# An eight-core CIN kernel: VectorE's field turns moved to the front, first weights in three aligned loads, five trial matmuls

## The chip, the cores and the metric

The kernel runs on all 8 cores of one Trainium2 chip, each with its own 128 of the 1024 batch rows; the cores exchange nothing. The metric is the device time of the slowest core, in microseconds. TensorE is called PE, VectorE DVE, ScalarE ACT, GpSimd POOL and SyncE (which issues all DMAs here) SP.

## The reference

A two-layer compressed interaction network. For each batch row, `x` is 32 fields by 64.

```
hidden = x
for (w, b) in ((w0, b0), (w1, b1)):
    z = einsum('bhd,bfd->bhfd', hidden, x).reshape(B, H * 32, 64)
    y = relu(einsum('bcd,oc->bod', z, w) + b)          # 128 outputs
    layer 1: hidden, direct = y[:, :64], y[:, 64:]
    layer 2: direct = y
    finals.append(direct)
return concatenate(finals, axis=1).sum(-1)             # 64 + 128 sums for each batch row
```

## The kernel before

A core's 128 rows are 16 chunks of 512 columns (8 rows by 64). Products of two fields stand on the partitions. A *tile* is one DVE product of 128 x 512; two tiles make a *step* (`PAIR = 2`). Layer 1 of a chunk has two steps (the products of unlike fields; the pair weights are added in advance, `folded_w1`) and one small matmul for the squares. Layer 2 has eight steps: steps 0 to 3 take the hidden rows as they are (`hidden_ps`), 4 to 7 take them swapped (`swapped_ps`). The other factor is `x_rot`, the fields turned by 1 to 8 places, eight tiles in four groups.

The order of all steps is written out in `STEPS`: first the two layer-1 steps of chunk 0, then sixteen rounds; round r has the two layer-1 steps of chunk r+1 (places 0 and 1) and the eight layer-2 steps of chunk r (places 2 to 9). Every engine walks this list in order. This text calls the steps n0, n1 (chunk 0, layer 1), n2, n3 (chunk 1, layer 1), n4 to n11 (chunk 0, layer 2), n12 to n21 (round 1) and n22 on (round 2).

For a step of kind N, DVE writes `z` (L776) and PE multiplies it as plain fp32 (L464, two trace records for each tile). For kind P, DVE writes `z`, ACT rounds it to `zh` (L534), POOL subtracts to `zl` (L309), and PE does three matmuls of a tile: `zh` by high and low weights (L474), and three steps later `zl` by high weights (L485). Kind V is like P with the subtraction on DVE. The ring of `z`, `zh`, `zl` has 6 slots. Round 0 has the kinds NNNPNPNNNP, so n5 and n7 are the first that need ACT and POOL.

The start matters here. SP issues, in this order: `x_base`, `x_row` of chunk 0, the first weights `w_first` in two loads (`load_w1(0)`, `load_w1(1)`, L326), `x_row` of chunk 1, two groups of `x_rot` of chunk 1 (`load_rot(1, 0)`, `load_rot(1, 1)`, L330), layer-2 weights, and others; after `swap(0)`, which waits for the first `hidden`, it issues the last quarter of the layer-2 weights and then `load_rot(2, 0)`, which n12 needs. The `x_rot` of chunk 0 alone isn't loaded: DVE makes it from `x_base` by eight shuffles, two for each group, in `turn(g)` (L784). POOL folds the two halves of `w_first` (L705), subtracts the first square (L684), and makes the low part of the squares' weights (L715). ACT copies `row_ps` (L611), squares (L617, L620), rounds `wq` (L644) and `w1h` (L647), and then writes `hidden_ps` (L553) and `hidden` (L560) of chunk 0. The two products n0 and n1 need only turns 0 and 1, n6 needs turn 2, n7 turn 3. PE begins with `WARM` trial matmuls of a tile of zeros (L509, two trace records each), whose result nobody reads. It then does n0, n1, the squares of chunk 0 (L501), n2, n3, and so on.

The rows of `w_first` in HBM are `FIRST_W` = 1282 floats, or 5128 bytes, apart; the two loads take columns 0 to 511 and 512 to 1281.

Of the kernel before, what the change touches and what calls it, by code (L numbers as in the profile page):

```python
# [27 lines left out]
P = 128  # L28
# [9 lines left out]
PAIR = 2  # L38
T1 = 4
# [42 lines left out]
LOW_LAG_DVE, LOW_LAG_POOL = 1, 3  # L82
LOW_LAG = {DVE: LOW_LAG_DVE, POOL: LOW_LAG_POOL}

WARM = 7

HALF_W1 = PAIR * SIZE
W1_AT = (0, 2 * HALF_W1)
SQ_AT, BIAS_AT = 4 * HALF_W1, 4 * HALF_W1 + 2 * SIZE  # L90
FIRST_W = BIAS_AT + 2

class Step:
# [86 lines left out]
def build(nc, x_rots, x_rows, x_own, x_first, w_first, w2, out_direct, out_top):  # L181
    with ExitStack() as ctx:
        def sb(name, shape, dt=F32):
            return ctx.enter_context(nc.sbuf_tensor(name, shape, dt))
# [4 lines left out]
        def sem(name):  # L189
            return ctx.enter_context(nc.semaphore(name))  # L190
# [16 lines left out]
        direct, top = sb("direct", [P, C // 2]), sb("top", [P, C])  # L207
        sum_direct = sb("sum_direct", [P, CORE_BATCH // 2])
        sum_top = sb("sum_top", [P, CORE_BATCH])
        raw_w1 = sb("raw_w1", [P, -(-FIRST_W // 64) * 64])  # L210
        folded_w1 = sb("folded_w1", [P, T1, SIZE])
        w1h, w1l = sb("w1h", [P, T1, SIZE], F32R), sb("w1l", [P, T1, SIZE], F32R)
        wq = sb("wq", [SQ_ROWS, 2, SIZE], F32R)
# [8 lines left out]
        z_ps = ps("z_ps", [P, PAIR * C])  # L222

        s_zeros = sem("s_zeros")
        s_w1 = [sem(f"s_w1_{i}") for i in range(2)]
        s_w2 = [sem(f"s_w2_{i}") for i in range(4)]
        s_folded = sem("s_folded")
        s_w1high = sem("s_w1high")
# [47 lines left out]
        def slot(step):  # L276
            return step.n % RING
# [34 lines left out]
        def sums_of_first(chunk):  # L312

            return y2[:, chunk, :] if chunk == 1 else y1[:, :]
# [4 lines left out]
        def _(sp):  # L319
            def load_row(chunk):  # L320
                row = x_rows[bass.ds(chunk * P, P), :] if chunk else x_first[:, C:2 * C]
                sp.dma_start(x_row[:, chunk % XBUF, :], row).then_inc(s_row[chunk % XBUF], 16)

            def load_w1(i):
                at = slice(W1_AT[i], FIRST_W if i else W1_AT[1])
                sp.dma_start(raw_w1[:, at], w_first[:, at]).then_inc(s_w1[i], 16)  # L326

            def load_rot(chunk, g):
                to = x_rot[:, chunk % XBUF, g * PAIR:(g + 1) * PAIR, :].rearrange("p t c -> p (t c)")
                sp.dma_start(to, x_rots[bass.ds((chunk * GROUPS + g) * P, P), :]).then_inc(s_rot[chunk % XBUF][g], 16)  # L330
# [60 lines left out]
            load_row(0)  # L391
            load_w1(0)
            load_w1(1)
            load_row(1)
            load_rot(1, 0)
            load_rot(1, 1)
# [31 lines left out]
        def _(pe):  # L428
# [78 lines left out]
            nothing = bass.AP(none.tensor, none.offset, [none.ap[0], [0, C // SIZE], [1, SIZE]])  # L507
            for _ in range(WARM):
                pe.matmul(y2[:, Y2BUF - 1, :], zeros[:, :], nothing, start=True, stop=True)  # L509
# [13 lines left out]
        def _(act):  # L523
# [19 lines left out]
            def relu_hidden(chunk):  # L543
                y = sums_of_first(chunk)
                summed(1, chunk)

                if not chunk:
                    act.wait_ge(s_w1[1], 16)
                elif chunk < HALVED:
                    act.wait_ge(s_prod, hidden_half_done(chunk - 1))  # L550
                if chunk < HALVED:
                    for half in range(2):
                        act.activation(hidden_ps[half * HID:(half + 1) * HID, :], y[0:HID, :],  # L553
                                       ACT.Relu, bias=bias_of(1, slice(0, HID))).then_inc(s_hidden_ps, 1)

                wait(act, s_swapped, 48 * chunk)
                if chunk > HALVED:
                    act.wait_ge(s_doubled, 16 * (chunk - HALVED))
                    act.wait_ge(s_hidden_ps, hiddens(chunk - 1))
                act.activation(hidden[0:HID, :], y[0:HID, :], ACT.Relu, bias=bias_of(1, slice(0, HID)))\  # L560
                   .then_inc(s_hidden, 1)
# [17 lines left out]
            def hidden_half_done(chunk):  # L579
                return next(s.n + 1 for s in STEPS if (s.layer, s.chunk, s.k) == (2, chunk, HIDDEN_HALF - 1))  # L580
# [59 lines left out]

            copy_row(0)
            square_alone(0)
            act.wait_ge(s_w1[1], 16)
            act.activation(wq[:, :, :].rearrange("p s o -> p (s o)"), raw_w1[0:SQ_ROWS, SQ_AT:BIAS_AT],  # L644
                           ACT.Copy).then_inc(s_wqhigh, 1)
            act.wait_ge(s_folded, 2)
# [85 lines left out]
        @block.vector  # L732
        def _(dve):
            def z_free(step):

                if step.kind == DVE:
                    wait(dve, s_low[DVE], count(step.n, DVE))
                elif step.n >= RING:
                    used = STEPS[step.n - RING]
                    if used.kind == NATIVE:  # L740
                        dve.wait_ge(s_mmhigh, used.n + 1)
                    elif used.kind == POOL:
                        dve.wait_ge(s_low[POOL], count(used.n + 1, POOL))

            def factors_there(step):
                b, g = step.chunk % XBUF, step.group()
                if step.layer == 1:
                    dve.wait_ge(s_row_ps, step.chunk + 1)
                if step.layer == 2 and step.k == 0:
                    dve.wait_ge(s_hidden_ps, hiddens(step.chunk))  # L750
                if step.layer == 2 and step.k == HIDDEN_HALF:
                    dve.wait_ge(s_swapped_ps, step.chunk + 1)
                if step.layer == 1 or step.k in range(T1 // PAIR, HIDDEN_HALF):
                    if step.chunk or g >= TURNED:
                        dve.wait_ge(s_rot[b][g], rots_loaded(step.chunk, g))
                    else:
                        dve.wait_ge(s_turned, (g + 1) * PAIR)

            def product(step):
                together = [step, STEPS[step.n + 1]] if joined(step) else [step]  # L760
                for s in together:
                    z_free(s)
                    factors_there(s)
                b, g, tiles = step.chunk % XBUF, step.group(), PAIR * len(together)
                if step.layer == 1:
                    at = row_ps[:, :]
                else:
                    at = hidden_ps[:, :] if step.k < HIDDEN_HALF else swapped_ps[:, :]

                factor = bass.AP(at.tensor, at.offset, [at.ap[0], [0, tiles], [1, C]])  # L770
                if step.kind == DVE:
                    to = z_ps[:, :].rearrange("p (t c) -> p t c", c=C)
                else:
                    to = z[:, slot(step):slot(step) + len(together), :]
                    to = to.rearrange("p s (t c) -> p (s t) c", c=C)
                dve.tensor_tensor(to, factor, x_rot[:, b, g * PAIR:g * PAIR + tiles, :],  # L776
                                  ALU.mult).then_inc(s_prod, len(together))

            def turn(g):

                if g == 0:
                    dve.wait_ge(s_base, 16)
                for t in range(g * PAIR, (g + 1) * PAIR):
                    dve.stream_shuffle(x_rot[:, 0, t, :], x_base[:, :],  # L784
                                       [(i + 1 + t) % QUAD for i in range(QUAD)]).then_inc(s_turned, 1)

            def sum_direct_of(chunk):

                dve.wait_ge(s_direct, 2 * (chunk + 1))
                n = BPC // 2  # L790
                dve.tensor_reduce(sum_direct[:, chunk * n:(chunk + 1) * n],
                                  direct[:, :].rearrange("p (b d) -> p b d", d=DIM), AX_X, ALU.add)\
                   .then_inc(s_sum_direct, 1)

            def sum_last_top(chunk):

                dve.wait_ge(s_top, 1)
                dve.tensor_reduce(sum_top[:, chunk * BPC:(chunk + 1) * BPC],  # L798
                                  top[:, :].rearrange("p (b d) -> p b d", d=DIM), AX_X, ALU.add)\
                   .then_inc(s_sum_top, BPC)  # L800

            turn(0)
            product(STEPS[0])
            turn(1)

            product(STEPS[1])

            turn(2)
            for step in STEPS[T1 // PAIR:]:
                if step.n == 3 * T1 // PAIR:  # L810
                    turn(3)
                if not follows(step):
                    product(step)
                behind = STEPS[step.n - SUB_LAG]
                if behind.kind == DVE:
                    subtract(dve, behind)
                if step.round == 0 and step.at == len(ORDER) // 2:
                    sum_direct_of(0)
                if step.at == SUM_DIRECT_AT and step.round > 0:
                    sum_direct_of(step.round)  # L820
            for behind in STEPS[-SUB_LAG:]:
                if behind.kind == DVE:
                    subtract(dve, behind)
            sum_last_top(NCHUNK - 1)
# [57 lines left out]
```

## Time and profile before

| | us |
|---|---|
| median of 3 runs (lowest, highest) | 275.96 (255.33, 276.12) |
| the profiled execution | 254.79 |
| its span on the slowest core, core 0 | 253.0 |
| spans of the eight cores | 251.2 (core 7) to 253.0; core 4 has 252.6, core 5 253.0 |
| busy PE, DVE, POOL, ACT on core 0 | 247.8, 232.4, 227.1, 219.4 |

The span runs from a core's first instruction to its last; the time has 1.8 us more around it. Busy times of PE count overlapping matmuls by modelled ends, so that PE's idle time is read from its weight loads. Where two records of a queue follow each other, the distance of their starts is the cost of one.

### The profile page before, as it was taken

How to read it: one execution, taken by the hardware profiler on the slowest of the kernel's cores; microseconds unless marked ns; L12 is line 12 of the kernel's file. 1: busy time of each engine (PE TensorE's matmuls, PEld its weight loads, DVE VectorE, ACT ScalarE, POOL GpSimd, SP SyncE). 2: the span in 40 equal slices, each digit the busy share in tenths (PEclk: the TensorE clock that was granted, in tenths of full speed). 3: DMA queues.
4: the chain of work that ended last, by engine and by line, in shares of the span. 5: the costliest groups of instructions: out<-in, count | busy, mean ns of one | idle time of the engine just before them, and what ended most of it. 6: DMA issues, size and time to landing. Idle time of an engine off the chain costs nothing.

```text
span 253.0 us, 3446 instructions; the slowest of 8 cores (251.2 to 253.0 us)
## 1 busy us (share of the span) xinstructions
PE 247.8 (98%) x914; PEld 172.0 (68%) x914; DVE 232.4 (92%) x226; ACT 219.4 (87%) x481; POOL 227.1 (90%) x108
## 2 busy tenths in 40 slices
PE   8999999999999999999999999999999999999994
PEld 3444566777777876776777777786777777786662
DVE  2889999799999998999999999999999999996991
ACT  2678979899898999899997989979998998978872
POOL 0659999999969999999999999995999999998890
PEclk9999999999999999999999999999999999999999
DMA  5979887979768695888849697696968777612000
GB/s 154 309 181 209 266 223 224 265 209 205 223 178 246 138 248 167 201 266 157 263 103 279 191 227 216 113 291 158 267 162 241 196 203 220 164 68 65 5 0 10
DMA packets 18644, 47.52 MB, mean 188 GB/s; under 512 B 3200, under 2 KB 3328, under 8 KB 18624
## 3 DMA queue, kind: packets, MB, share of 16 engines
q1 hardware_dynamic: 18624, 47.30, 69.6%
q14 instruction: 13, 0.11, 0.2%
q8 instruction: 7, 0.11, 0.2%
HBM read 38.54 MB, written 0.10 MB: 153 GB/s over the span
## 4 chain that ended last, share of the span: by engine, by line
PE 88%; ACT 4%; issue 3%; DVE 2%; POOL 2%; ACTq 0%; DVEq 0%; POOLq 0%
PE y L474 41%; PE y L464 21%; PE y L485 21%; PE y L509 4%; ACT zh L534 2%; DVE z L776 1%; PE y L501 1%; POOL zl L309 1%; ACT top L595 1%; ACT hidden_ps L553 1%; POOL w2l L698 0%; DVE z_ps L776 0%; ACT direct L575 0%; ACT top L603 0%; DVE sum_top L798 0%
## 5 line engine op out<-in xcount | busy, mean ns | idle before, releaser
L309 POOL TENSOR_TENSOR zl<-z,zh 128x1024 fp32r<-128x1024 f32 x89 | 211.0, 2410 | 8.7 <-ACT zh L534 8.4
L534 ACT ACTIVATE zh<-z 128x1024 fp32r<-128x1024 f32 x89 | 94.3, 1071 | 9.9 <-DVE z L776 9.6
L474 PE MATMUL y<-zh,w2h 128*128 128x512 f32 x188 | 83.6, 445 | 0.4 <-POOL w2l L698 0.4
L474 PE MATMUL y<-zh,w2l 128*128 128x512 f32 x188 | 73.6, 392 | 0.0
L776 DVE TENSOR_TENSOR z<-swapped_ps,x_rot 128x1024 f32<-128x1024 f32 x56 | 66.0, 1218 | 0.0
L464 PE MATMUL y<-z,raw_w 128*128 128x512 f32 x136 | 63.8, 592 | 0.0
L776 DVE TENSOR_TENSOR z<-hidden_ps,x_rot 128x1024 f32<-128x1024 f32 x52 | 62.5, 1217 | 1.3 <-ACT hidden_ps L553 0.7
L485 PE MATMUL y<-zl,w2h 128*128 128x512 f32 x188 | 55.9, 397 | 0.0
L474 PEld LDWEIGHTS y<-zh,w2h 128*128 128x128 f32 x188 | 35.3, 188 | 15.5 <-issue 6.8
L309 DVE TENSOR_TENSOR zl<-z_ps,zh 128x1024 fp32r<-128x1024 f32 x33 | 40.2, 1218 | 3.7 <-ACT zh L534 3.7
L474 PEld LDWEIGHTS y<-zh,w2l 128*128 128x128 f32 x188 | 35.4, 188 | 12.0 <-issue 5.5
L485 PEld LDWEIGHTS y<-zl,w2h 128*128 128x128 f32 x188 | 35.2, 188 | 9.4 <-issue 1.4
L464 PEld LDWEIGHTS y<-z,raw_w 128*128 128x128 f32 x136 | 25.6, 189 | 20.1 <-issue 17.5
L534 ACT ACTIVATE zh<-z_ps 128x1024 fp32r<-128x1024 f32 x33 | 34.2, 1038 | 3.9 <-DVE z_ps L776 3.5
L595 ACT ACTIVATE top<-y,raw_w 128x64 f32<-128x64 f32 x120 | 36.2, 324 | 0.3
L595 ACT ACTIVATION_READ_ACCUMULATOR top<-y,raw_w 128x1 f32 x120 | 25.9, 216 | 0.0
L776 DVE TENSOR_TENSOR z<-row_ps,x_rot 128x1024 f32<-128x1024 f32 x19 | 23.2, 1219 | 2.2 <-ACT row_ps L611 0.9
L474 PE MATMUL y<-zh,w1h 128*128 128x512 f32 x56 | 23.6, 422 | 0.3 <-ACT zh L534 0.3
L474 PE MATMUL y<-zh,w1l 128*128 128x512 f32 x56 | 21.9, 391 | 0.0
L776 DVE TENSOR_TENSOR z_ps<-hidden_ps,x_rot 128x1024 f32<-128x1024 f32 x12 | 14.7, 1226 | 2.5 <-ACT hidden_ps L567 2.4
L776 DVE TENSOR_TENSOR z_ps<-row_ps,x_rot 128x1024 f32<-128x1024 f32 x13 | 16.0, 1227 | 0.1
L575 ACT ACTIVATE direct<-y,raw_w 64x256 f32<-64x256 f32 x32 | 15.1, 471 | 0.8
(40 smaller groups left out, 174.8 us busy)
## 6 DMA issues: line engine op xcount, KB each, us to landing
x_rot<-x_rots SPq DMA_DIRECT2D x60, 512.0 KB, 8.2
x_row<-x_rows SPq DMA_DIRECT2D x15, 256.0 KB, 3.8
swapped<-hidden SPq DMA_DIRECT2D x32, 64.0 KB, 2.1
swapped<-hidden SPq DMA_DIRECT2D x16, 128.0 KB, 2.4
sq_parts<-sq_high SPq DMA_DIRECT2D x28, 64.0 KB, 2.0
hidden<-hidden SPq DMA_DIRECT2D x13, 128.0 KB, 2.6
raw_w<-w SPq DMA_DIRECT2D x4, 256.0 KB, 9.9
sq_parts<-sq_low SPq DMA_DIRECT2D x14, 64.0 KB, 1.9
```

The costliest lines, as they stand in the source:

```text
L309: eng.tensor_tensor(zl[:, slot(step), :], from_z, zh[:, slot(step), :].bitcast(F32), ALU.subtract).then_inc(s_low[step.kind], 1)
L464: mm = pe.matmul(y, w[:, step.k * PAIR + j, :], z[:, slot(step), j * C:(j + 1) * C], start=step.first() and j == 0, stop=step.layer == 2 a ...
L474: mm = pe.matmul(y, w[:, step.k * PAIR + j, :], zh[:, slot(step), j * C:(j + 1) * C], start=step.first() and j == 0 and w is wh, stop=Fals ...
L485: mm = pe.matmul(sums_of(step), wh[:, step.k * PAIR + j, :], zl[:, slot(step), j * C:(j + 1) * C], start=False, stop=step.layer == 2 and s ...
L501: pe.matmul(sums_of_first(chunk), wq[:, int(chunk >= SQ_ALONE), :], sq_parts[:, chunk % SQ_BUF, :], start=False, stop=True, skip_group_che ...
L509: pe.matmul(y2[:, Y2BUF - 1, :], zeros[:, :], nothing, start=True, stop=True)
L534: act.activation(zh[:, slot(step), :], from_z, ACT.Copy).then_inc(s_high, 1)
L553: act.activation(hidden_ps[half * HID:(half + 1) * HID, :], y[0:HID, :], ACT.Relu, bias=bias_of(1, slice(0, HID))).then_inc(s_hidden_ps, 1)
L575: act.activation(direct[half * HID:(half + 1) * HID, :], y[HID:P, half * C // 2:(half + 1) * C // 2], ACT.Relu, bias=bias_of(1, slice(HID, ...
L595: act.activation(top[:, cols], y2[:, chunk % Y2BUF, cols], ACT.Relu, bias=bias_of(2, slice(0, P)), accum_out=sum_top[:, n:n + 1]).then_inc ...
L776: dve.tensor_tensor(to, factor, x_rot[:, b, g * PAIR:g * PAIR + tiles, :], ALU.mult).then_inc(s_prod, len(together))
```

## The change

DVE does turns 0 and 1 ahead of its first product and turns 2 and 3 ahead of round 0, where turn 1 stood between the products n0 and n1 and turn 3 stood in the middle of round 0. PE does five trial matmuls instead of seven. The first weights come in three loads, of columns 0 to 511, 512 to 1023, and 1024 to 1281 (the squares' weights and the biases), each with a semaphore of its own; POOL's folds wait for the first and the second, and ACT waits for the third where it waited for the second. The rows of `w_first` in HBM are padded with zeros to `FIRST_ROW` = 1344 floats, or 5376 bytes.

```diff
-WARM = 7
+WARM = 5
...
+FIRST_ROW = -(-FIRST_W // 64) * 64
...
-        s_w1 = [sem(f"s_w1_{i}") for i in range(2)]
+        s_w1 = [sem(f"s_w1_{i}") for i in range(3)]
...
             def load_w1(i):
-                at = slice(W1_AT[i], FIRST_W if i else W1_AT[1])
+                at = slice(*(*W1_AT, SQ_AT, FIRST_W)[i:i + 2])
                 sp.dma_start(raw_w1[:, at], w_first[:, at]).then_inc(s_w1[i], 16)
...
             load_w1(1)
+            load_w1(2)
...
-            act.wait_ge(s_w1[1], 16)
+            act.wait_ge(s_w1[2], 16)
...
             turn(0)
+            turn(1)
             product(STEPS[0])
-            turn(1)
-
             product(STEPS[1])
-
             turn(2)
+            turn(3)
             for step in STEPS[T1 // PAIR:]:
-                if step.n == 3 * T1 // PAIR:
-                    turn(3)
                 if not follows(step):
                     product(step)
...
-    shared = {"w_first": np.concatenate([*halves, wsq, bias], axis=1), "w2": w2}
+    blank = np.zeros((P, FIRST_ROW - FIRST_W), w0.dtype)
+    shared = {"w_first": np.concatenate([*halves, wsq, bias, blank], axis=1), "w2": w2}
```

## Rows read from the trace of the kernel before

**Rows 1.** Span and granted clock of the slowest core

```profile
core 0: 253.0 us, clock 1.000
```

**Rows 2.** Timeline of PE's weight loads, core 0: start, us, engine, operation [idle before]

```profile
8.32 0.19 PEld L509 LDWEIGHTS y<-zeros 128*128 128x128 f32 x1 [0.24 <-issue]
...
22.98 0.19 PEld L474 LDWEIGHTS y<-zh,w2h 128*128 128x128 f32 x1 [0.87 <-issue]
...
45.70 0.19 PEld L474 LDWEIGHTS y<-zh,w1h 128*128 128x128 f32 x1 [0.67 <-issue]
...
236.11 0.19 PEld L474 LDWEIGHTS y<-zh,w2h 128*128 128x128 f32 x1 [0.17 <-issue]
```

**Rows 3.** Timeline of PE's matmuls, core 0

```profile
13.75 0.47 PE L501 MATMUL y<-sq_parts,wq 96*128 96x512 f32 x1
14.64 3.70 PE L464 MATMUL y<-z,folded_w 128*128 128x512 f32 x8 [0.41 <-DVE z L776]
```

**Rows 4.** Timeline of DVE, core 0

```profile
3.43 0.72 DVE L784 STREAM_SHUFFLE x_rot<-x_base 128x512 f32<-128x512 f32 x1
...
5.30 1.23 DVE L776 TENSOR_TENSOR z<-row_ps,x_rot 128x1024 f32<-128x1024 f32 x1 [0.52 <-ACT row_ps L611]
...
13.36 2.49 DVE L776 TENSOR_TENSOR z<-row_ps,x_rot 128x1024 f32<-128x1024 f32 x2 [2.94 <-DMA x_rot<-x_rots]
15.77 2.35 DVE L776 TENSOR_TENSOR z<-hidden_ps,x_rot 128x1024 f32<-128x1024 f32 x2
18.04 0.01 DVE L784 LOAD_MASK_SELECT x_rot<-x_base  x1
...
19.30 2.35 DVE L776 TENSOR_TENSOR z<-hidden_ps,x_rot 128x1024 f32<-128x1024 f32 x2
...
26.41 1.23 DVE L776 TENSOR_TENSOR z<-row_ps,x_rot 128x1024 f32<-128x1024 f32 x1
```

**Rows 5.** Timeline of POOL, core 0

```profile
7.84 0.73 POOL L705 TENSOR_TENSOR folded_w<-raw_w 128x256 f32<-128x256 f32 x1 [6.90 <-DMA raw_w<-w_first]
10.85 0.72 POOL L705 TENSOR_TENSOR folded_w<-raw_w 128x256 f32<-128x256 f32 x1 [2.28 <-DMA raw_w<-w_first]
19.28 2.39 POOL L309 TENSOR_TENSOR zl<-z,zh 128x1024 fp32r<-128x1024 f32 x1 [1.17 <-ACT zh L534]
27.99 1.29 POOL L690 TENSOR_TENSOR sq_low<-sq,sq_high 128x512 fp32r<-128x512 f32 x1 [0.24 <-ACT sq_high L633]
```

**Rows 6.** Timeline of ACT, core 0

```profile
14.31 1.33 ACT L553 ACTIVATE hidden_ps<-y,raw_w 64x512 f32<-64x512 f32 x2 [0.52 <-issue]
...
21.69 1.06 ACT L534 ACTIVATE zh<-z 128x1024 fp32r<-128x1024 f32 x1 [0.82 <-DVE z L776]
...
35.72 1.32 ACT L553 ACTIVATE hidden_ps<-y,raw_w 64x512 f32<-64x512 f32 x2
```

**Rows 7.** Timelines: core 4 (last trial, n2, n4), core 7 (n4), core 5 (n12)

```profile
9.26 0.19 PEld L509 LDWEIGHTS y<-zeros 128*128 128x128 f32 x1 [0.24 <-issue]
...
12.03 2.57 DVE L776 TENSOR_TENSOR z<-row_ps,x_rot 128x1024 f32<-128x1024 f32 x2 [1.69 <-DMA x_rot<-x_rots]
15.40 2.36 DVE L776 TENSOR_TENSOR z<-hidden_ps,x_rot 128x1024 f32<-128x1024 f32 x2 [0.80 <-ACT hidden_ps L553]
...
14.02 2.36 DVE L776 TENSOR_TENSOR z<-hidden_ps,x_rot 128x1024 f32<-128x1024 f32 x2
...
26.30 1.23 DVE L776 TENSOR_TENSOR z<-row_ps,x_rot 128x1024 f32<-128x1024 f32 x1 [0.28 <-DMA x_rot<-x_rots]
```

**Rows 8.** Windows, core 0: stretch, us; at the end clock, DMA share, GB/s

```profile
3.00:7.50 4.50, 4.50 (x10) 1.86 (x9) 3.55 (x9) 1.67 (x3) 0.00 (x0) 1.00 0.93 209
...
9.50:13.50 4.00, 3.43 (x8) 1.06 (x6) 1.06 (x4) 2.31 (x5) 2.51 (x3) 1.00 0.94 226
```

**Rows 9.** DMA issue of `load_rot(2, 0)` on core 0, issued at 18.80, KB, us to landing

```profile
x_rot<-x_rots SPq DMA_DIRECT2D x1, 512.0 KB, 6.4
```

**Rows 10.** Timeline of PE's weight loads, core 2

```profile
13.79 0.30 PEld L464 LDWEIGHTS y<-z,folded_w 128*128 128x128 f32 x2 [1.78 <-DVE z L776]
```

More of the change, by code:

```diff
@@ L209, in build @@
         sum_top = sb("sum_top", [P, CORE_BATCH])
-        raw_w1 = sb("raw_w1", [P, -(-FIRST_W // 64) * 64])
+        raw_w1 = sb("raw_w1", [P, FIRST_ROW])
         folded_w1 = sb("folded_w1", [P, T1, SIZE])
@@ L642, in _ @@
             square_alone(0)
-            act.wait_ge(s_w1[1], 16)
+            act.wait_ge(s_w1[2], 16)
             act.activation(wq[:, :, :].rearrange("p s o -> p (s o)"), raw_w1[0:SQ_ROWS, SQ_AT:BIAS_AT],
```

## The prediction

> **What bounds the kernel now.** I read the spans first, then PE's weight loads in time, then the other engines at the places where PE stops. The slowest core is core 0 with 253.0 us at the full clock [rows 1]. The time of the profiled execution is 254.79, so 1.8 us lie around the span. PE's weight loads are to be read for idle time: 0.24 between two loads is the normal distance in fp32 work, more is a wait. After 22.98 there is one real wait, 0.67 at 45.70, and from there to 236 none [rows 2]. So PE is full for about 190 us, and none of the edits touches that work. The change can gain only by letting this full stretch begin earlier, or by closing the two waits ahead of it.
>
> What sets the beginning is seen on DVE. Its product n2 starts at 13.36 after 2.94 of waiting for `x_rot`, n3 follows, and n4 starts at 15.77 right behind [rows 4]. PE takes n2 at 14.64, as its product is done [rows 3], and `hidden_ps` is ready at 14.31 + 1.33 = 15.64, just before n4 asks for it [rows 6]. So on core 0 the landing of `load_rot(1, 0)` holds the start, and the chain of the squares and `hidden_ps` is 0.13 behind it. The eight cores are an experiment of their own: core 0 has n4 at 15.77 and ends at 253.0 (237.2 later), core 4 15.40 and 252.6 (237.2), core 7 14.02 and 251.2 (237.2) [rows 4, 7]. A microsecond at n4 is a microsecond at the end. On core 4 n4 waited 0.80 for `hidden_ps`, not for `x_rot`.
>
> **The change part by part.**
>
> *Five trials.* Two trials are four records of 0.43, or 1.72. On core 0 the last trial loads at 8.32 and n0 can load 0.43 later, at 8.75 [rows 2]; the fold that n0 needs ends at 7.84 + 0.73 = 8.57 [rows 5]. With five trials PE is free at 7.03, so n0 begins about 0.2 earlier, and n1 waits for the second fold as before (10.85 + 0.72 = 11.57). Nothing of that reaches n4 on core 0. On core 4 the last trial loads only at 9.26 [rows 7], n0 at 9.69, and its eight records, the squares and `hidden_ps` stand in a row behind that, up to n4 at 15.40. Here up to 1.72 would go, but n3 becomes the next limit: n2 at 12.03 plus 2.4 is 14.45, so core 4 gains about 0.9. It isn't the slowest core, so this helps the time only when a late trial stage would have been the slowest.
>
> *Turns ahead of the products.* A turn is 19.30 - 18.04 = 1.26 [rows 4]. With two turns first, n0's product starts at 3.43 + 2 x 1.26 + 0.2 = 6.15 and not at 5.30. It ends at 7.3, before the fold at 8.57, so that delay is covered by the fold; without that cover it would cost 0.85. n1's product ends near 8.5, ahead of 9.1 before, and turns 2 and 3 run to 11.0. DVE then still waits for `x_rot` until 13.36. The cover of the two turns is thus 2.3 us on core 0; where it is gone (`x_rot` early), the turn costs up to 0.3, since DVE's whole list ahead of n2 takes 4 x 1.26 + 2 x 1.2 + 0.2 = 7.6 from the landing of `x_base`.
>
> *Turn 3 out of round 0.* DVE has no idle time from 13.36 to n12 at 26.41 and beyond [rows 4]. Taking 1.26 out there moves n6 from 19.30 to 18.1 and all products behind it. What follows that? First, ACT's rounding of n7 waited 0.82 for DVE [rows 6]; it comes 0.82 earlier, and PE's wait at 22.98 closes. Its real cost isn't 0.87 but the distance of matmul starts over that of the same pattern elsewhere, 0.33. Second, POOL: from 19.28 it works without a pause to 27.75, and its start hangs on n5, which the turn doesn't precede. It gains only the 0.24 at 27.99 [rows 5]. Third, ACT's `hidden_ps` of round 1 at 35.72 [rows 6] stood behind a rounding; now it stands behind PE's squares, which end at 35.5 and come 0.33 earlier: 0.5 in all. ACT is busy from there to the matmul at 45.70, so that wait shrinks too, and PE's full stretch begins about 0.5 earlier. The two PE waits together are 0.33 + 0.42, so the most that this part can give is 0.8, the least 0. I take 0.5, of the 1.26.
>
> *Three aligned loads.* The bytes ahead of the rotations stay the same; SP issues one more DMA, 0.47 later for all that follow. What `x_rot` gains or loses isn't in the trace. Against: 0.45 later, if the queue weren't backed up. For: the same rotations landed in time for n2 at 12.03 on core 4 and not at 13.36 [rows 4, 7], so 1.3 is the most. While `w_first` came in, from 3.0 to 7.5, the queue moved 209 GB/s at a busy share of 0.93; from 9.5 to 13.5, with only aligned rows under way, 226 at 0.94 [rows 8]. That is 8% of some 3 us: I take 0.2, nearest to that row. The second fold no longer waits for the squares' columns, a third of the second load, perhaps 0.6 earlier. It shortens the chain to `hidden_ps`, where ACT's own list (0.42 for `wq`, `w1h`, the row and two squares, 3.0 in all from the last load) is next; this chain was second on core 0 and gives nothing there.
>
> The Trainium skill has a rule for this load: by "DMA: Bandwidth & Descriptors", section "How a descriptor splits into AXI transactions", a descriptor that doesn't start at a multiple of 256 bytes is fetched from the boundary below and pays a transaction more. Rows 5128 bytes apart break this, rows 5376 bytes apart (21 x 256) don't, so a 2048-byte piece would need 8 transactions and not 9, an estimate of 11% of these loads, or 0.35 us in place of 0.2. By that rule the sum would be 0.15 lower.
>
> **The sum** on core 0: 0 for the trials, 0 for the turns ahead, 0.5 for turn 3, 0.2 for the loads: 254.79 - 0.7 = 254.1. The likeliest case's own range takes the bounds: at the good end 1.3 for the landing, where another core at n4 = 14.9 would then be the slowest (0.85), and 0.8 behind it: 253.1; at the bad end no gain behind n4, and the 0.5 by which the lowest run shown (255.33) stands over the profiled one: 255.4. To the median of the runs the profiled execution stands 21 us lower: of three runs two lie at 276. Nothing in the change bears on what sets these two levels, and I can't say where a median of a few runs falls; so the range reaches up to 276.2.
>
> **The rivals.**
>
> *The next rotations take the wait's place.* With DVE 1.26 earlier, n12 wants `load_rot(2, 0)` at 25.15. On core 0 it was issued at 18.80 and took 6.4 [rows 9], so it is there at 25.2; on core 5, where DVE waited 0.28, at 26.2 [rows 7]. If it lands as late as that, n12 stays where it was and only PE's wait at 22.98 closes, given back at 45.70: 254.8. For it: core 5 is one of the two slowest. Against: PE asks for n12 only at 31.0, and its issue hangs on `hidden`, which comes no later. 0.2.
>
> *The head shrinks on all cores.* If the landing of the first rotations moves by the full 1.3, the sum is 254.79 - 0.85 - 0.5 = 253.4. For: the other cores had it. Against: core 0 may just be last in a shared memory whatever the row pitch. 0.2.
>
> *Slower: the clock falls between the trials and n0.* PE would be idle from 7.03 to 8.6 on core 0. If it then ran n0 and n1 at 1.2 GHz, where trials stand 0.86 apart and not 0.43, the eight records would end at 8.6 + 6.9 = 15.5, the squares come at 15.6 in place of 13.75 [rows 3], and `hidden_ps` is ready 1.9 later, at 17.5. n4 moves from 15.77 to 17.5: 254.79 + 1.75 - 0.5 = 256.0. It decides as soon as n0 and n1 run at half speed. Against: on core 2 PE loaded nothing for 1.78 at 13.79 [rows 10], and loads behind stood 0.43 apart. But more work lay before that. 0.07.
>
> *The change does nothing to the time:* core 0's wait for `x_rot` stays, and the half microsecond drowns in what x landing times do from run to run. 254.8. 0.13.
>
> **How the numbers follow.** The forecast has 0.4 (254.1), the rivals 0.2 (254.8), 0.2 (253.4), 0.07 (256.0) and 0.13 (254.8). All lie within 1% of the profiled time; 2%, about what a measurement of this kernel can tell from no change, is 5.1 us. Only an effect that I name nowhere leads beyond: faster 0.03, slower 0.02, same 0.95. The range from 253.1 holds all cases.
>
> **What would show it.** Right: DVE's eight shuffles all before n2; n6 directly behind n5 on DVE; PE's wait ahead of n7 gone; n4 to the end of the span 236.7 on most cores where it was 237.2; late-trial cores with n4 under 15.0. The rotations' landing on the slowest core tells the loads' part. Wrong: a new wait of DVE for `x_rot` at n12, n0 and n1 with loads 0.86 apart, or n4 to the end unchanged. The prediction fails most easily on the landing of the first rotations, which decides the slowest core and which I could only bound.

## The result, and the profile after

The changed kernel took 275.87 us in the median of 4 executions (275.53 to 290.55); the kernel before, run beside it, 265.64 (255.22 to 276.12, 4 executions). The ratio taken by the measurement is 1.0799, 95% interval 1.0753 to 1.0846: 8% slower, where no change was forecast. The profiled execution took 275.83. Executions of one kernel differ in the clock that single cores are granted, and this ratio sets executions of the kernel before in which all eight cores had the full clock against a changed kernel that had no such execution.

The spans show at once that the loss isn't spread over the cores. First column the core, then its span and mean granted clock, changed kernel:

```profile
core 0: 251.1 us, clock 0.999
core 1: 253.0 us, clock 1.000
core 2: 273.9 us, clock 0.890
core 3: 273.6 us, clock 0.890
core 4: 251.7 us, clock 1.000
core 5: 252.8 us, clock 1.000
core 6: 274.0 us, clock 0.890
core 7: 274.0 us, clock 0.890
```

Four cores end as they did before [rows 1]. Two pairs of neighbours, 2 and 3, 6 and 7, end 21 us later at a lower clock. Windows of core 6 show when; after each engine's busy time stand granted clock, DMA share and GB/s:

```profile
8.00:12.00 4.00, 3.93 (x9) 1.63 (x9) 2.92 (x9) 2.53 (x5) 3.64 (x5) 1.00 1.01 290
12.00:12.50 0.50, 0.00 (x0) 0.00 (x0) 0.38 (x1) 0.42 (x1) 0.50 (x2) 0.92 0.89 193
12.50:13.40 0.90, 0.00 (x1) 0.00 (x1) 0.87 (x2) 0.88 (x3) 0.90 (x1) 0.81 0.99 191
...
20.00:170.00 150.00, 150.00 (x492) 107.44 (x491) 128.18 (x117) 121.88 (x263) 127.19 (x58) 0.81 0.68 186
170.00:250.00 80.00, 80.00 (x314) 59.19 (x313) 76.17 (x71) 70.57 (x156) 74.14 (x33) 0.99 0.67 181
```

The clock goes to 0.81 between 12.0 and 12.5, with no PE work in that window, stays there until a little after 172, and comes back under the same load. From 30 to 160 core 6 issues 433 matmul records; in the kernel before the same core issues 506:

```profile
30.00:160.00 130.00, 129.74 (x506) 94.74 (x505) 126.42 (x117) 120.59 (x273) 127.33 (x56) 1.00 0.72 208
```

```profile
30.00:160.00 130.00, 130.00 (x433) 94.50 (x432) 110.69 (x101) 103.48 (x224) 108.41 (x48) 0.81 0.66 181
```

The first row is before, the second after. PE is busy in every moment of the second, DVE and POOL are less busy than before: they wait for PE. 14% fewer records over some 160 us are about 23 us of work, and the spans differ by 21.6 (252.4 before): the low clock is the whole loss.

The start itself changed as the edits say. PE's weight loads of core 7, where the last trial loads at 7.05 and n0 at 7.79, and of core 0:

```profile
10.91 0.19 PEld L504 LDWEIGHTS y<-sq_parts,wq 96*128 96x128 f32 x1 [0.24 <-issue]
13.42 0.34 PEld L467 LDWEIGHTS y<-z,folded_w 128*128 128x128 f32 x2 [2.31 <-DVE z L779]
```

```profile
11.29 0.19 PEld L504 LDWEIGHTS y<-sq_parts,wq 96*128 96x128 f32 x1 [0.36 <-issue]
12.80 0.30 PEld L467 LDWEIGHTS y<-z,folded_w 128*128 128x128 f32 x2 [1.33 <-DVE z L779]
```

On core 0 the squares' load was at 13.72 and n2's at 14.64 before. Now n0 and n1 are done by about 11.2 on nearly all cores, and PE waits 0.5 to 2.3 ahead of n2. In the kernel before this wait was 0.24 to 0.73 on seven cores and 1.78 on one [rows 10]. So two things stand out: a longer wait ahead of n2, and a lower clock that sets in during that wait.

On the four cores at the full clock DVE shows what became of turn 3. Core 1:

```profile
14.24 4.61 DVE L779 TENSOR_TENSOR z<-hidden_ps,x_rot 128x1024 f32<-128x1024 f32 x4
18.76 0.41 DVE L794 TENSOR_REDUCE sum_direct<-direct 128x4 f32<-128x256 f32 x1
21.38 4.62 DVE L779 TENSOR_TENSOR z<-swapped_ps,x_rot 128x1024 f32<-128x1024 f32 x4 [2.21 <-ACT swapped_ps L590]
```

n4 to n7 run in one piece, where turn 3 had stood in the middle [rows 4], but n8 then waits 2.21 for `swapped_ps`. ACT, asked for it, waits for the swap's DMA, and behind that wait stands its rounding of n7, for which PE waits in turn:

```profile
20.67 0.60 ACT L590 ACTIVATE swapped_ps<-swapped 128x512 f32<-128x512 f32 x1 [1.67 <-DMA swapped<-hidden]
...
21.73 1.04 ACT L537 ACTIVATE zh<-z 128x1024 fp32r<-128x1024 f32 x1
...
22.91 0.47 PE L477 MATMUL y<-zh,w2h 128*128 128x512 f32 x1 [1.41 <-ACT zh L537]
```

From n4's start to the end this core took 238.8 and core 5 took 238.5, cores 0 and 4 took 237.1 and 237.2; before it was 237.2 on six cores, 237.5 and 237.7 on the others.

### The profile page after: what moved, and what is told of

Its sections match the earlier page's. It is cut to its first block, busy times and chain, and to the rows that moved or that the text cites. A ratio compares the mean times of both kernels' runs of the same rounds, so it can differ in the third digit from the quotient of the medians.

```text
span 274.0 us, 3439 instructions; the slowest of 8 cores (251.1 to 274.0 us)
## 1 busy us (share of the span) xinstructions
PE 267.8 (98%) x910; PEld 187.5 (68%) x910; DVE 234.6 (86%) x226; ACT 219.4 (80%) x481; POOL 226.5 (83%) x108
## 4 chain that ended last, share of the span: by engine, by line
PE 94%; DMA 3%; SPq 1%; DVE 1%; ACT 0%; issue 0%; DVEq 0%
PE y L477 44%; PE y L467 26%; PE y L488 22%; DMA x_rot<-x_rots 3%; PE y L504 1%; SPq L328 0%; DVE z L779 0%; SPq L324 0%; ACT top L606 0%; DVE sum_top L801 0%; SPq L392 0%; DVEq L800 0%; DVEq L758 0%
## 5 line engine op out<-in xcount | busy, mean ns | idle before, releaser
L477 PE MATMUL y<-zh,w2h 128*128 128x512 f32 x188 | 89.6, 476 | 0.0
L477 PE MATMUL y<-zh,w2l 128*128 128x512 f32 x188 | 78.0, 415 | 0.0
L467 PE MATMUL y<-z,raw_w 128*128 128x512 f32 x136 | 72.0, 658 | 0.0
L488 PE MATMUL y<-zl,w2h 128*128 128x512 f32 x188 | 60.1, 422 | 0.0
L477 PEld LDWEIGHTS y<-zh,w2h 128*128 128x128 f32 x188 | 38.6, 206 | 15.1 <-issue 7.1
L477 PEld LDWEIGHTS y<-zh,w2l 128*128 128x128 f32 x188 | 38.6, 205 | 13.7 <-issue 6.9
L488 PEld LDWEIGHTS y<-zl,w2h 128*128 128x128 f32 x188 | 38.4, 204 | 9.9 <-issue 1.8
L467 PEld LDWEIGHTS y<-z,raw_w 128*128 128x128 f32 x136 | 28.3, 208 | 22.6 <-issue 19.9
L563 ACT ACTIVATE hidden<-y,raw_w 64x512 f32<-64x512 f32 x16 | 10.9, 680 | 22.9 <-PE y L488 18.9
L477 PE MATMUL y<-zh,w1h 128*128 128x512 f32 x56 | 25.2, 451 | 0.0
```

Source lines behind the costliest of these rows:

```text
L467: mm = pe.matmul(y, w[:, step.k * PAIR + j, :], z[:, slot(step), j * C:(j + 1) * C], start=step.first() and j == 0, stop=step.layer == 2 a ...
L477: mm = pe.matmul(y, w[:, step.k * PAIR + j, :], zh[:, slot(step), j * C:(j + 1) * C], start=step.first() and j == 0 and w is wh, stop=Fals ...
L488: mm = pe.matmul(sums_of(step), wh[:, step.k * PAIR + j, :], zl[:, slot(step), j * C:(j + 1) * C], start=False, stop=step.layer == 2 and s ...
```

## The experiments

All are compared with the kernel before on the same chip. The runs fell on four chips, called A to D, and the chips turned out to matter: on A the kernel before has all cores at the full clock in most executions, on B, C and D in none. "Low" is a pair of neighbour cores with a mean granted clock under 0.95; in every execution the two cores of a pair agreed. The chip of the result above is not on record; its times and clocks are those of chip A.

### Chip A: the change again, and each part alone (e1 to e4)

e1 is the changed kernel. e2 to e4 are the kernel before with one part each:

```diff
-WARM = 7
+WARM = 5                       # e2
```

```diff
             turn(0)            # e3
+            turn(1)
             product(STEPS[0])
-            turn(1)
             product(STEPS[1])
             turn(2)
+            turn(3)
...
-                if step.n == 3 * T1 // PAIR:
-                    turn(3)
```

e4 has `load_w1(2)`, the three semaphores, the two ACT waits (one is shown) and the padded rows (not shown).

```diff
-        s_w1 = [sem(f"s_w1_{i}") for i in range(2)]
+        s_w1 = [sem(f"s_w1_{i}") for i in range(3)]      # e4
...
-                at = slice(W1_AT[i], FIRST_W if i else W1_AT[1])
+                at = slice(*(*W1_AT, SQ_AT, FIRST_W)[i:i + 2])
...
+            load_w1(2)
...
-                    act.wait_ge(s_w1[1], 16)
+                    act.wait_ge(s_w1[2], 16)
```

> The changed kernel unaltered, to count how often its cores get the lower granted clock. Theory G (gap): PE stands 1.3 to 2.3 us ahead of n2 on all cores and all restart within 0.7 us, and that brings the 0.81 clock; then nearly every execution has cores at a mean clock near 0.89 and a time near 275.5, in 5 of 5, and the kernel before fewer. Theory C (chance): the clock level is drawn anew in each execution whatever the kernel; then some executions are near 254.5 and the share of low ones is that of the kernel before on this chip.

> The kernel before with five trial matmuls alone. Theory G: PE finishes n0, n1 up to 1.7 us sooner on cores whose trials ran late, so the wait ahead of n2 grows on those; low clock in nearly all executions, 275. Theory C: as often as the kernel before. Where an execution stays at the full clock: 254.0 to 255.3, at most 0.5 below before.

> The kernel before with the turns moved alone, seven trials, two loads. Theory G: wait ahead of n2 as in the kernel before, so the clock levels are as in the kernel before. Theory C: the same. In an execution at full clock 0.5 below before (254.3); a rival, that it is the turns that thicken the head's work and bring the low clock, expects 275 always.

> The kernel before with the three aligned loads alone. Theory G: fold 1 comes earlier (8.0 to 9.7 as in the changed kernel, where before had 8.2 to 10.85), so PE ends n1 earlier where trials were early, and the wait ahead of n2 grows by up to 0.5; low clock more often than before. Theory C: as often as before. At full clock 0.2 below before.

| | executions | with all at the full clock | low pairs | median us | ratio (interval) |
|---|---|---|---|---|---|
| before | 29 | 17 | 14 of 116 | 255.28 | |
| e1, the change | 6 | 0 | 16 of 24 | 275.61 | 1.0825 (1.0793 to 1.0856) |
| e2, five trials | 13 | 7 | 6 of 52 | 255.45 | 1.0003 (0.9987 to 1.0020) |
| e3, turns | 12 | 8 | 6 of 48 | 254.97 | 1.0001 (0.9969 to 1.0033) |
| e4, loads | 14 | 6 | 10 of 56 | 275.12 | 0.9996 (0.9981 to 1.0011) |

With the four executions of the result the change has 0 of 10 at the full clock on all cores, and 29 low pairs of 40. Chance (theory C) is out: the kernel before on the same chip has 14 of 116. And no single part does it: 12, 13 and 18 low pairs in 100 against 12 in 100. Theory G expected nearly every execution of e2 to be low, and 6 of 13 were. The median of 275.12 for e4 comes from 8 executions of 14 with a low pair, against 12 of 29 before, which these counts can't tell apart; its ratio, taken at the full clock, is 1. What lowers the clock in every execution needs at least two of the parts.

The profiled execution of e1 had all four pairs low. Core 4:

```profile
8.00:11.50 3.50, 3.50 (x9) 1.54 (x9) 3.40 (x9) 2.69 (x5) 2.93 (x4) 1.00 1.01 310
11.50:12.00 0.50, 0.35 (x2) 0.00 (x0) 0.23 (x1) 0.09 (x2) 0.50 (x1) 1.00 0.88 184
12.00:13.00 1.00, 0.00 (x0) 0.00 (x0) 0.99 (x1) 0.97 (x2) 1.00 (x2) 0.82 0.84 180
13.00:20.00 7.00, 6.95 (x15) 3.23 (x16) 6.08 (x6) 4.01 (x7) 4.03 (x3) 0.81 0.96 271
```

Again the fall lies at about 12.0, in the wait, a microsecond ahead of n2 at 13.04. On all 12 low cores of the two profiles (this and that of the result) it comes before n2's first load, by 0.1 to 1.4. That refutes one half of theory G, that the joint restart at n2 does it. Its other half, the long wait ahead of n2 on both cores of a pair, doesn't fit the profile of the result. There cores 0, 1, 4 and 5 waited 1.25 to 1.53 and kept the full clock, while of the low pair 2 and 3 one core waited only 0.50. Core 1, then core 2:

```profile
12.85 0.30 PEld L467 LDWEIGHTS y<-z,folded_w 128*128 128x128 f32 x2 [1.53 <-DVE z L779]
...
13.31 0.34 PEld L467 LDWEIGHTS y<-z,folded_w 128*128 128x128 f32 x2 [0.50 <-DVE z L779]
```

Measured from n0's first load on the later core of a pair, the first fall is 3.9 to 4.2 later in all six pairs; measured from the squares' load there it varies between 0.3 and 1.1. e4's one low pair is another case: cores 6 and 7 ran n0, n1 and n2 without a stop, and fell at 16, 3.3 after the first of them began n2. Windows of core 6:

```profile
12.00:16.00 4.00, 4.00 (x11) 1.91 (x10) 3.16 (x4) 1.96 (x4) 1.46 (x2) 1.00 0.86 212
16.00:17.00 1.00, 1.00 (x4) 0.47 (x3) 1.00 (x1) 0.84 (x2) 0.16 (x1) 0.82 0.91 338
17.00:170.00 153.00, 152.76 (x498) 109.15 (x497) 132.38 (x126) 124.62 (x268) 130.78 (x59) 0.81 0.68 188
```

e3 also tests the turn's term by itself. It has no wait for `swapped_ps` and n4 starts between 14.42 and 15.46, but n4 to the end is 237.2 on all eight cores (237.15 to 237.27). Taking 1.26 off DVE in round 0 gave nothing, and the 0.5 expected of e3 didn't come. Its trace names the reason, which the kernel before had hidden under "issue". Core 0 of e3:

```profile
19.87 1.04 ACT L534 ACTIVATE zh<-z 128x1024 fp32r<-128x1024 f32 x1
20.70 1.28 POOL L698 TENSOR_TENSOR w2l<-raw_w,w2h 128x512 fp32r<-128x512 f32 x1
22.07 0.47 PE L474 MATMUL y<-zh,w2h 128*128 128x512 f32 x1 [0.67 <-POOL w2l L698]
```

n7's rounding ends at 20.91, but PE starts n7 at 22.07, when POOL has made the low part of the second quarter of the layer-2 weights. In the kernel before, core 0 has the same order: POOL ends that part at 22.90 and PE starts n7 at 23.01.

```profile
21.62 1.28 POOL L698 TENSOR_TENSOR w2l<-raw_w,w2h 128x512 fp32r<-128x512 f32 x1
...
23.01 0.47 PE L474 MATMUL y<-zh,w2h 128*128 128x512 f32 x1
```

### Chip B: pairs of parts, and the wait made and filled (e5 to e8)

e5 is the change with `WARM = 7`. e6 is the change with DVE's old order. e7 is the kernel before with

```diff
-                    pe.wait_ge(s_prod, step.n + 1)
+                    pe.wait_ge(s_prod, step.n + 1 + (step.n == 2))
```

in PE's native branch, and e8 is the change with two trial matmuls more behind the squares of chunk 0:

```diff
                         squares(step.chunk)
+                        if step.chunk == 0:
+                            for _ in range(2):
+                                pe.matmul(y2[:, Y2BUF - 1, :], zeros[:, :], nothing, start=True, stop=True)
```

> The changed kernel with seven trials (turns and loads moved). Theory G (the wait of PE ahead of n2, on both cores of a pair, 1.2 or more as in every pair of the changed kernel, brings the 0.81 clock 4 us after n0): trials fill PE until 8.2 to 9.7, the wait ahead of n2 shrinks under 1.0 on most cores, low clock on about 12 to 20 of 100 pairs, median near 254.5 to 275 as before. Rival J (the denser, joint start of DVE, POOL and PE makes the current, whatever PE's wait): turns and loads are both still there, so most pairs stay low, 275.5 in all executions.

> The changed kernel with the turns where they were (five trials and three loads). Theory G: PE's wait ahead of n2 depends on how soon n1's product is done (9.1 to 10.4 with a turn between, 8.3 to 9.3 without), so the wait shrinks by about 1 us on cores where the product was last, and low clock falls to 12 to 40 of 100 pairs. Rival J: falls likewise if it is DVE's density. Rival T (trials and loads alone): stays near 70 of 100.

> The kernel before, but PE waits for the product of n3 too before it begins n2, which adds about 1.2 us to its wait ahead of n2 and nothing else. Theory G: low clock on most pairs (over 50 of 100), 275.5 nearly always. Rivals J and T: low clock as in the kernel before (12 of 100 pairs), and at the full clock about 1.2 later, 255.5 to 256.5.

> The changed kernel with two more trial matmuls of zeros (1.7 us) between the squares of chunk 0 and n2, so that PE hardly waits ahead of n2. Theory G, if it is activity that counts: low clock falls to that of before, 12 of 100 pairs, times near 254.5. If current counts (zeros draw little) or rival J: stays near 70 of 100 pairs, 275.5.

On this chip every pair was low in all 46 executions, the 11 of the kernel before among them (276.73 to 278.66, median 278.42), with the clock going up and down between 0.81 and 1.00 all along. So the question of the low share wasn't answered here. (e5's expectation has every pair of the changed kernel waiting 1.2 or more ahead of n2 on both cores; core 2 in the profile of the result, with 0.50, is against that.) The differences of the means to before, with twice their standard error: e5 -0.3 (0.5), e6 -0.9 (0.7), e7 +1.3 (0.6), e8 -0.2 (0.5).

### Chip C: the same question again (e9 to e12, and e17, e18)

e9 is the kernel before with five trials and the turns moved, e10 and e17 are the kernel of e5, e11 that of e6, e12 and e18 that of e7.

> The kernel before with five trials and the turns moved, two loads. On a chip where the kernel before is mostly at the full clock: theory G (PE's wait ahead of n2 of 1.2 or more on both cores of a pair brings the 0.81 clock about 4 us after n0): the wait comes from trials and turns together, so over 50 of 100 pairs low. Rival L, that the loads are a needed part: near the 12 of 100 of before. If the kernel before is itself low throughout, this run says nothing of either and gives only the small terms.

> The changed kernel with seven trials, again, on whatever chip this is. Theory G: waits ahead of n2 of 0.24 to 1.1, low clock near that of before (12 to 25 of 100 pairs). Rival J (turns and loads thicken the start, trials play no part): near 70 of 100. If the kernel before is low throughout, nothing.

> The changed kernel with the turns where they were, again. Theory G: the wait ahead of n2 stays under 1.2 on at least one core of most pairs, low clock in 12 to 40 of 100. Rival T (trials with loads suffice): near 70 of 100. If the kernel before is low throughout, nothing.

> The kernel before with PE's n2 held until n3's product is done, again. Theory G: over 50 of 100 pairs low. Rivals: 12 of 100 as before, and 1.2 us later than before at the full clock. If the kernel before is low throughout, nothing.

> The changed kernel with seven trials. Where before is mostly at the full clock: theory G 12 to 25 of 100 pairs low, rival J near 70 of 100. Where before is low throughout: within 0.5 us of before, either way.

> The kernel before with PE's n2 held until n3's product is done. Where before is mostly at the full clock: theory G over 50 of 100 pairs low; rivals as before. Where before is low throughout: 0.5 to 1.5 us above before, which is what a microsecond ahead of n2 costs there.

Here too the kernel before has no execution at the full clock (medians 269.56 and 269.49 of 11 each). Differences of means: e9 -0.1 (0.6), e10 0.0 (0.6), e11 -0.5 (0.4), e12 +1.0 (0.8), e17 -0.1 (0.5), e18 +1.8 (0.6). They tell nothing of the low share on chip A. They do give the price of a wait put ahead of n2: one DVE product, about 1.2 us, more to wait for costs 1.0 to 1.8 on both chips, the half clock shown next included. And the only kernels here that came out below the kernel before by more than the error are e6 and e11, the change without the moved turns; with the turns moved as well nothing of that is left (e5, e9, e10, e17).

In e12 one core shows something else. PE's weight loads of core 4 and its windows:

```profile
15.77 0.30 PEld L464 LDWEIGHTS y<-z,folded_w 128*128 128x128 f32 x2 [2.46 <-DVE z L776]
...
17.84 0.34 PEld L464 LDWEIGHTS y<-z,folded_w 128*128 128x128 f32 x1 [0.52 <-issue]
18.69 0.34 PEld L464 LDWEIGHTS y<-z,folded_w 128*128 128x128 f32 x1 [0.52 <-issue]
```

```profile
12.00:16.00 4.00, 1.86 (x5) 0.64 (x5) 2.74 (x3) 3.47 (x7) 3.40 (x4) 1.00 0.90 247
16.50:19.50 3.00, 3.00 (x4) 1.01 (x3) 3.00 (x7) 2.12 (x4) 1.37 (x2) 0.50 0.60 143
20.00:27.00 7.00, 7.00 (x23) 3.98 (x22) 7.00 (x8) 6.07 (x11) 7.00 (x5) 1.00 0.90 247
```

After a wait of 2.46 PE ran at 0.50, 1.2 GHz, with loads 0.85 apart, and came back to 2.4 GHz at about 19.8. The same stands on core 5 of e7 (wait 2.73) and core 0 of e18 (3.55); core 7 of e12 waited 2.80 without it.

### Chip D: the change itself and the three pairs of parts (e13 to e16)

e13 is the changed kernel, e14 that of e9, e15 that of e5, e16 that of e6.

> The changed kernel unaltered, on whatever chip this is. If the kernel before is mostly at the full clock here: low clock on about 70 of 100 pairs, 275.5 in nearly all executions. If the kernel before itself has a clock that goes up and down throughout on this chip: theory G or J (the 0.81 clock that the change brings is one step at the start) expects no step of 8%, but the small terms alone, a ratio between 0.995 and 1.0. Theory C would have seen equal shares for both kernels on the first chip, and is out.

> Five trials and the turns, two loads. Where before is mostly at the full clock: theory G over 50 of 100 pairs low; rival L (the loads are needed) near 12 of 100. Elsewhere within 0.3 us of the changed kernel.

> Turns and loads, seven trials. Where before is mostly at the full clock: theory G 12 to 25 of 100 pairs low; rival J near 70 of 100. Elsewhere within 0.5 us of the changed kernel, above it.

> Five trials and loads, turns as before. Where before is mostly at the full clock: theory G 12 to 40 of 100 pairs low; rival T near 70 of 100. Elsewhere within 0.5 us of the changed kernel.

The kernel before has a median of 278.63 (35 executions, 276.65 to 291.11), the changed kernel 277.95 (12, 276.58 to 279.75), ratio 0.9984, interval 0.9957 to 1.0011. The others have 1.0007 (0.9971 to 1.0043), 1.0002 (0.9969 to 1.0034) and 0.9990 (0.9951 to 1.0030). So the 8% is no property of the change alone. Where the clock is low for the kernel before too, the change costs nothing. Core 0 of e13:

```profile
8.00:17.00 9.00, 7.61 (x18) 3.40 (x19) 7.92 (x14) 5.77 (x11) 5.78 (x7) 1.00 0.94 269
17.00:33.00 16.00, 15.54 (x41) 8.41 (x40) 14.12 (x14) 13.49 (x20) 14.27 (x9) 0.83 0.76 209
33.00:60.00 27.00, 27.00 (x95) 20.04 (x95) 23.57 (x23) 22.79 (x49) 24.15 (x11) 0.85 0.72 215
```

This core waited 1.84 ahead of n2, more than most on chip A, and held the full clock through it until after 17. On this chip none of the eight cores fell before n2. The wait by itself is thus not enough, as the full-clock cores of the result's profile show on chip A too.

## Why the prediction was wrong

**The step that failed** is the sentence "Nothing in the change bears on what sets these two levels". The two levels, 255 and 276, were in the runs shown, and I took them for something that falls on any kernel alike. No row stood behind putting the change's effect on them at nothing. On chip A the kernel before had a low pair in 12 of 29 executions and the change in 6 of 6 (10 of 10 with the result's); a low pair costs it some 21 us. The forecast of 254.1 is the time of an execution that the changed kernel never had there. That the range reached to 276.2 was a hedge on an unexplained number, not a mechanism; faster or slower by over 2% had 0.05 together.

**The slower rival** had the right engine, but the wrong place and level. It let the clock fall to 1.2 GHz between the trials and n0. In the change no core did that: PE waited up to 1.7 there (core 6), and n0's loads stand 0.43 apart. e2, five trials alone, is at 1.0003. What came was 0.81, set in ahead of n2, held for some 160 us, on pairs of cores. The half clock does exist behind PE's longer waits ahead of n2, as e7, e12 and e18 show, for 3.3 to 3.4 us.

**Turn 3, forecast at 0.5:** 0. I read PE's wait at 22.98 [rows 2] as a wait for n7's rounding [rows 6], because DVE, ACT and PE stood in that order. It was POOL's low part of the layer-2 weights, which ends at 22.90 in the kernel before and hangs on n5, not on the turn. I had the POOL row just ahead of it in hand [rows 5], said rightly that the turn doesn't precede its chain, and didn't ask whether PE waits for what follows. e3 measures the term: n4 to the end 237.2, as before.

**The wait that took its place.** I named `load_rot(2, 0)` at n12. In the change DVE's new wait is for `swapped_ps` at n8, on six of eight cores, 0.3 to 2.2. Cores 1 and 5, with the waits of 2.2 and 2.0, take 1.6 and 1.3 longer from n4 to the end. The wait that PE shows there isn't DVE's at n8, though. The same late swap holds ACT, so n7's rounding on core 1 ends only at 22.77, and PE waits 1.41 for it. An earlier DVE did run into a DMA, as I had said, but into another transfer, and it reached PE by way of ACT, which I hadn't named. That this wait is all of the 1.6 is not shown: core 2 of e4 takes 238.6 from n4 to the end with no wait for `swapped_ps`.

**Trials and turns ahead:** right as far as chip A shows. On the late-trial cores 4 to 6 n4 started between 15.18 and 15.40 and now starts between 14.27 and 14.51, and the turns ahead of the products cost nothing that e3 could measure (1.0001). n4 now starts between 13.98 and 14.70, where it was 14.02 to 15.77. **Loads:** the second fold starts between 7.9 and 9.7, where it was 8.2 to 10.85, but e4's ratio is 0.9996 (0.9981 to 1.0011), so at the full clock it is worth 0.2% at most, and the 0.2 us forecast can't be told from nothing. **The whole gain of 0.7** isn't shown either. The cores of e1 that kept the full clock have a mean span of 251.85 (16 cores), those of the result 252.53 (6 cores), together 252.04; those of the kernel before have 252.24 (204 cores). That is 0.2 less, with 0.3 for twice the error.

**What stays open** is how the change lowers the clock on chip A. Shown: it takes more than one part; it sets in 3.9 to 4.2 after the later core of a pair has begun n0, ahead of n2; a long wait ahead of n2 alone doesn't do it, on chip D or on chip A. One reading was not tested: in the two profiles of the change on chip A 15 of 16 cores begin n0 within 0.6 us of each other (7.8 to 8.35) and nearly all run n0 and n1 through, so that all engines of all cores take up real data at once. In the kernel before, and with five trials or other turns or loads alone, either n0 is spread (8.40 to 9.69 before, 8.25 to 9.74 in e3, 8.19 to 9.23 in e4) or most cores stop for 0.6 to 1.5 ahead of n1 (e2). It doesn't say why in the result's profile the pairs 0 and 1, 4 and 5 kept the full clock, which began n0 with the others (7.86 to 8.06), while the pair with the one late core, 2 at 9.01, did not; nor does it cover e4's low pair. The runs that would have told this from the wait ahead of n2, the pairs of parts and the filled wait, fell on chips where the kernel before has low pairs in every execution. That the joint start is the cause is a guess, and which two parts are needed is open as well.

The Trainium skill, "TensorE: Matmul & The Clock Gate", Part 1, describes a peak-current limit that takes "the whole die" to 13/16 of the clock when a third core of it runs dense matmuls, and keeps it there while the load lasts. The level agrees with the traces (0.81).
## What to carry to other kernels

When the runs of a kernel lie at two levels, that is the first thing to explain: look at each core's granted clock, count how many cores of how many executions are low, and treat that count as a result that an edit can change. Compare on the same chip with many executions; on chip A three small edits were harmless alone and cost 8% together. And before removing work ahead of a waiting engine, list every semaphore that the engine waits on there: here a wait put down to "issue" had POOL's weights behind it.

## What the runs showed of the hardware

- Granted clocks go by pairs of neighbour cores (0 and 1, 2 and 3, 4 and 5, 6 and 7): in no execution looked at did the two differ by more than 0.01. The half clock falls on single cores: core 5 of e7, 4 of e12 and 0 of e18 had it, their neighbours 4, 5 and 1 stayed at 1.00 in that stretch.
- On chip A, in all seven low pairs profiled, a pair once at 0.81 stays there to a little after 172 us and then has 1.00, a span of 273.6 instead of 252.2. In some executions a pair has a mean of 0.82 (spans of 288 to 291). On chips B, C and D the clock goes up and down between 0.81 and 1.00, first falling to 0.81 at 14 us or later, for spans of 260 to 279 (up to 289 in one execution).
- The same kernel takes 255.3 (A), 269.5 (C), 278.4 (B) and 278.6 (D) in the median on four chips.
